# Roots of the norms on ScalarE in place of GpSimd, with new orders of work on four engines

**Profile.** The page is one execution under the profiler, slowest core; times in us unless marked ns, Lnnn a source line. Parts: engine busy times, 40 slices in busy tenths (PEclk is TensorE's granted clock), DMA queues, the critical chain, the costliest instruction groups (busy, mean ns, idle before and its releaser), DMA issues. The chain is left out here.

```text
span 417.4 us, 19436 instructions; the slowest of 8 cores (410.0 to 417.4 us)
## 1 busy us (share of the span) xinstructions
PE 357.4 (86%) x8504; PEld 260.6 (62%) x8504; DVE 247.5 (59%) x630; ACT 204.6 (49%) x398; POOL 254.6 (61%) x233
## 2 busy tenths in 40 slices
PE   1737779998889888989999998988998979879986
PEld 1422446766666656567657766676656767668874
DVE  3066487358945884685477646784167746374273
ACT  2293555456654665465545645555446532242421
POOL 3008538894889487955885578656685588774000
PEclk9997965999999999995999699978699586985999
DMA  7202020000090004000300030002000020000200
GB/s 212 90 0 104 3 67 5 2 4 4 5 312 22 4 5 131 2 5 4 131 2 4 5 127 6 3 5 68 2 2 4 5 68 2 28 5 4 101 2 13
DMA packets 5412, 16.32 MB, mean 39 GB/s; under 512 B 848, under 2 KB 1744, under 8 KB 4944
## 3 DMA queue, kind: packets, MB, share of 16 engines
q1 hardware_dynamic: 4464, 14.48, 10.5%
q10 hardware_dynamic: 864, 0.60, 0.6%
HBM read 14.94 MB, written 0.13 MB: 36 GB/s over the span
## 5 line engine op out<-in xcount | busy, mean ns | idle before, releaser
L369 POOL TENSOR_TENSOR kq<-kq,level_matrices 128x640 f32<-128x640 f32 x48 | 67.9, 1414 | 65.8 <-PE ps L516 63.3
L373 POOL TENSOR_TENSOR k<-k,level_matrices 128x512 f32<-128x512 f32 x48 | 59.1, 1230 | 0.0
L486 PE MATMUL ps<-xnT,wa 128*128 128x131 f32 (+1 forms) x128 | 42.7, 472 | 1.5 <-ACTq L979 1.5
L1312 DVE SCALAR_TENSOR_TENSOR v<-level_matrices,wb,v 128x511 f32<-128x511 f32 (+2 forms) x48 | 41.5, 917 | 1.2 <-ACT level_matrices L977 1.2
L1312 DVE SCALAR_TENSOR_TENSOR k<-level_matrices,wa,k 128x511 f32<-128x511 f32 (+2 forms) x48 | 36.7, 801 | 7.3 <-ACT level_matrices L977 5.9
L574 PEld LDWEIGHTS ps<-r_q,level_matrices 32*32 32x32 f32 x2048 | 24.6, 122 | 20.5 <-issue 12.4
L516 PEld LDWEIGHTS ps<-kq,k 128*32 128x32 f32 x2048 | 22.4, 117 | 17.5 <-issue 8.7
L349 POOL TENSOR_TENSOR kq<-k,a 128x1024 f32<-128x1024 f32 x8 | 19.0, 2370 | 23.3 <-ACT q L1012 23.3
L486 PE MATMUL ps<-xnT,wb 128*128 128x512 f32 x64 | 32.9, 639 | 0.0
L559 PE MATMUL ps<-t_q,level_matrices 32*32 32x16 f32 x2048 | 25.9, 187 | 8.0 <-DVE t_q L1405 7.9
L574 PE MATMUL ps<-r_q,level_matrices 32*32 32x16 f32 x2048 | 28.3, 192 | 4.8 <-ACT level_matrices L1096 2.6
(11 more groups left out here) (165 smaller groups left out, 847.5 us busy)
## 6 DMA issues: line engine op xcount, KB each, us to landing
wa<-in_rows_a SPq DMA_DIRECT2D x8, 652.0 KB, 6.2
wb<-in_rows_b SPq DMA_DIRECT2D x8, 392.0 KB, 3.1
wc<-in_o_w SPq DMA_DIRECT2D x8, 256.0 KB, 3.5
d<-in_w_gate SPq DMA_DIRECT2D x1, 1024.0 KB, 7.3
d<-in_w_up SPq DMA_DIRECT2D x1, 1024.0 KB, 10.0
level_matrices<-in_w_down SPq DMA_DIRECT2D x1, 1024.0 KB, 6.0
small<-in_small_w SPq DMA_DIRECT2D x1, 280.0 KB, 6.2
k_hat<-in_x SPq DMA_DIRECT2D x2, 128.0 KB, 3.3
```

Of the source, the lines that this page charges most:

```text
L369: pool.tensor_tensor(second, second, before[:, :, 0].unsqueeze(2).broadcast_to([P, n, run]), ALU.mult)\
L373: pool.tensor_tensor(first, first, keys_before.unsqueeze(3).broadcast_to([P, PAIR, SEQ >> l, run]), ALU.mult).then_inc(sem["scaled"], 1)
L486: last = pe.matmul(out, w[:, w_at:w_at + P], src[:, k, first:] if kts > 1 else src[:, :], start=(k == 0), stop=(k == kts - 1))
L1312: dve.scalar_tensor_tensor(y, x, taps[:, at:at + 1], y, ALU.mult, ALU.add)\
```

**Starting point.**

- time, median of 3 runs: 420.49 us (419.66 to 426.0)
- the profiled execution's own time: 419.23 us
- its span on the slowest core: 417.4 us (all cores 410.0 to 417.4)
- TensorE matmul busy: 357.4 us (86%)
- GpSimd busy: 254.6 us (61%)
- VectorE busy: 247.5 us (59%)
- ScalarE busy: 204.6 us (49%)
- function-table loads of ScalarE: 26, of which three for each pair, 1.28 us each
- mean granted TensorE clock of this core: 0.880

**Task.**

```python
q, k, v = (silu(short_conv(xn @ w, conv_w)) for each)      # four taps along time
g = xn @ f_w1 @ f_w2
gk = -exp(A_log) * softplus(g + dt_bias)
beta = sigmoid(xn @ b_w)
q = q * rsqrt(sum(q * q) + 1e-6) * Dk ** -0.5
k = k * rsqrt(sum(k * k) + 1e-6)
for t in range(T):                                          # per head, S is 128 x 128
    S = S * exp(gk[t])
    S = S + beta[t] * k[t] outer (v[t] - k[t] @ S)
    o[t] = q[t] @ S
o = o * rsqrt(mean(o * o) + 1e-5) * o_norm_w * sigmoid(gate)
attn = o @ o_w
ffn = fwht(silu(gate_proj) * up_proj) @ w_down, its input xn through fwht too
out = x + attn + ffn
```

**Modification.** For each pair, the ten values under the roots (two query columns, eight key columns) went through one power on GpSimd, with the exponent -0.5 for the queries and 0.5 for the keys. Now ScalarE takes the square root of all ten, after `x_out(m, 1)`, and VectorE takes the reciprocal of the two query columns in `query_factors`. The power for the output's norm stays on GpSimd, but stands ahead of the next pair's first scaling. All four compute engines get new orders: on ScalarE the copy and the squares of the output move to the start of `body`, and the decay's exponential stands right after its softplus; on TensorE the steps of the scan are mixed with other products in another way; on VectorE the factors, masks and taps are. The boundary between two rounds of `body` is set at another place in the cycle too, so part of the lines move without a new order. The fill is reordered in the same manner, which is not shown, and so is the drain, of which TensorE's part is shown.

```diff
@@ -326,12 +326,6 @@
             pool.wait_ge(sem["var"], 1)
             pool.tensor_tensor(rstd, var_eps, sb["powers"][:, 0:NCH], ALU.pow).then_inc(sem["rstd"], 1)
 
-            def root(g):
-                pool.wait_ge(sem["ss_step"], g + 1)
-                wait(pool, sem["vn_ready"], PAIR * (g - 1))
-                wait(pool, sem["rq_ready"], 2 * (g - 1))
-                pool.tensor_tensor(roots[g % 2], ss_e, both_roots, ALU.pow).then_inc(sem["root"], 1)
-
             def output_root(g):
                 pool.wait_ge(sem["norm_step"], 4 * g + 3)
                 pool.tensor_tensor(rr, ms, inv_root, ALU.pow).then_inc(sem["norm_root"], 1)
@@ -405,7 +399,6 @@
                 scale(0, 3)
                 scale(0, 4)
                 scale(0, 5)
-                root(0)
                 scale(0, 6)
                 spread_queries(0)
                 spread_blocks(0)
@@ -415,28 +408,29 @@
                 scale(1, 2)
                 scale(1, 3)
                 scale(1, 4)
+                scale(1, 5)
+                spread_queries(1)
+                scale(1, 6)
 
             def body(b, m, s, f):
                 if m is not None:
-                    scale(m, 5)
-                    root(m)
-                    spread_queries(m)
-                    scale(m, 6)
                     spread_blocks(m)
                     scale(m, 7)
+                if s is not None:
+                    output_root(s)
                 if b is not None:
                     first_scales(b)
-                if s is not None:
-                    output_root(s)
-                if b is not None:
                     scale(b, 1)
                     scale(b, 2)
                     scale(b, 3)
                     scale(b, 4)
+                    scale(b, 5)
+                    spread_queries(b)
+                    scale(b, 6)
 
             def last_steps():
 
-                output_root(LAST)
+                output_root(7)
 
             first_steps()
...
 
             def body(b, m, s, f):
-                if f is not None:
-                    scan_u(f, 2)
                 if s is not None:
                     r_product(s, 1)
                     project_v(s, 1)
@@ -817,23 +809,25 @@
                     scan_out(f, 2)
                 if s is not None:
                     x_product(s, 2)
+                    project_gate(s)
+                    r_product(s, 2)
                 if f is not None:
                     scan_state(f, 3)
+                if s is not None:
+                    scores(s, 4)
+                if f is not None:
                     scan_u(f, 3)
                 if s is not None:
-                    r_product(s, 2)
-                    project_gate(s)
-                    scores(s, 4)
                     x_product(s, 3)
-                if f is not None:
-                    scan_out(f, NCH - 1)
                 if m is not None:
                     sums_of_products(m)
                 if s is not None:
                     r_product(s, 3)
                     scores(s, 5)
                     turn_v(s, 0)
-                    turn_v(s, 1)
+                if f is not None:
+                    scan_out(f, NCH - 1)
+                if s is not None:
                     x_product(s, 4)
                 if b is not None:
                     project_g(b, 0)
@@ -841,81 +835,85 @@
                     r_product(s, 4)
                     scores(s, 6)
                     x_product(s, 5)
-                    r_product(s, 5)
                 if b is not None:
                     project_k(b, 0)
                 if s is not None:
+                    r_product(s, 5)
+                    turn_v(s, 1)
                     turn_half(s)
+                if b is not None:
+                    project_g(b, 1)
+                if s is not None:
                     x_half(s)
                     r_half(s)
                     turn_keys(s)
-                    scan_u(s, 0)
                 if f is not None:
                     turn_o(f)
-                if b is not None:
-                    project_g(b, 1)
+                if s is not None:
+                    scan_u(s, 0)
+                if m is not None:
+                    spread_c(m)
+                if s is not None:
+                    scan_out(s, 0)
                 if m is not None:
                     pair_scores(m)
                 if s is not None:
-                    scan_out(s, 0)
-                if m is not None:
-                    spread_c(m)
-                if s is not None:
                     scan_state(s, 1)
                 if m is not None:
                     scores(m, 1)
+                if s is not None:
+                    scan_u(s, 1)
                 if b is not None:
                     project_k(b, 1)
                 if m is not None:
                     project_v(m, 0)
                 if s is not None:
-                    scan_u(s, 1)
+                    scan_out(s, 1)
                 if m is not None:
                     scores(m, 2)
                     x_product(m, 1)
                 if s is not None:
-                    scan_out(s, 1)
+                    scan_state(s, 2)
                 if b is not None:
                     project_q(b)
-                if s is not None:
-                    scan_state(s, 2)
                 if f is not None:
                     out_product(f)
+                if s is not None:
+                    scan_u(s, 2)
 
             def last_steps():
 
+                scores(7, 3)
                 r_product(7, 1)
-                scores(7, 3)
                 project_v(7, 1)
-                scan_u(6, 2)
-                scores(7, 4)
                 scan_out(6, 2)
                 x_product(7, 2)
+                scores(7, 4)
+                project_gate(7)
                 scan_state(6, 3)
-                scan_u(6, 3)
-                project_gate(7)
+                r_product(7, 2)
                 scores(7, 5)
-                r_product(7, 2)
                 x_product(7, 3)
                 r_product(7, 3)
+                scan_u(6, 3)
                 x_product(7, 4)
+                r_product(LAST, 4)
                 turn_v(LAST, 0)
-                r_product(LAST, 4)
+                turn_v(LAST, 1)
+                scan_out(6, NCH - 1)
                 scores(LAST, 6)
-                turn_v(LAST, 1)
                 x_product(LAST, 5)
-                scan_out(6, NCH - 1)
                 r_product(LAST, 5)
+                ffn_rotate()
+                turn_half(LAST)
                 turn_keys(LAST)
-                turn_half(LAST)
                 x_half(LAST)
                 r_half(LAST)
-                ffn_rotate()
+                ffn_gate_up(0, 1)
                 scan_u(LAST, 0)
                 scan_out(LAST, 0)
-                ffn_gate_up(0, 1)
+                ffn_gate_up(2, 3)
                 scan_state(LAST, 1)
-                ffn_gate_up(2, 3)
                 scan_u(LAST, 1)
                 ffn_gate_up(4, 5)
                 scan_out(LAST, 1)
@@ -925,8 +923,8 @@
                 turn_o(LAST - 1)
                 scan_out(LAST, 2)
                 scan_state(LAST, 3)
+                out_product(LAST - 1)
                 scan_u(LAST, 3)
-                out_product(LAST - 1)
                 scan_out(LAST, NCH - 1)
                 ffn_turn_back()
@@ -1071,6 +1069,12 @@
                 wait(act, sem["out_ready"], g)
                 act.activation(oT[:, :], o_raw[:, :], ACT.Square).then_inc(sem["o_sq"], 1)
 
+            def root(g):
+                act.wait_ge(sem["ss_step"], g + 1)
+                wait(act, sem["vn_ready"], PAIR * (g - 1))
+                wait(act, sem["rq_ready"], 3 * (g - 1))
+                act.activation(roots[g % 2], ss_e, ACT.Sqrt).then_inc(sem["root"], 1)
+
             def at_out(g):
 
                 act.wait_ge(sem["scores_ready"], SC_PER_PAIR * g + LEVELS)
...
             def body(b, m, s, f):
-                if s is not None:
-                    v_out(s, 1)
-                    x_out(s, 2)
-                if m is not None:
-                    query_square(m)
-                    key_square(m)
                 if f is not None:
-                    u_out(f, 3)
-                if s is not None:
-                    gate(s)
-                    x_out(s, 3)
-                    silu("v", v_s, s)
-                if m is not None:
-                    decay_out(m)
+                    o_out(f)
                 if s is not None:
                     x_out(s, 4)
+                if f is not None:
+                    o_square(f)
                 if b is not None:
                     decay_softplus(b, 0)
                 if s is not None:
                     x_out(s, 5)
+                    quads_out(s)
                     at_out(s)
-                    quads_out(s)
-                if f is not None:
-                    o_out(f)
-                if s is not None:
                     t_out(s)
```

(201 more changed lines are left out.)

35 lines of the change are left out of this document (11 added, 24 removed).

**Forecast.** The prediction took TensorE to bound the kernel where most of the change acts. Its terms, 3 + 4 + 1.5 - 1 = 7.5 us, brought 420.5 us to 413, with a range of 404 to 421.

**Outcome.** Run time went up by 3.8%.

The changed kernel took 433.59 us (median of 4 runs, 432.77 to 437.48) against 423.25 us (419.66 to 431.23) for the kernel before (four runs, one more than in the table ahead of the prediction); the ratio is 1.038, with a 95% interval of 1.022 to 1.055. It is slower. All ratios compare only executions in which no die of four cores ran longer at a lower clock than the other, so they can differ from the quotient of two medians printed beside them (here 1.024).

A forecast was written before the change was run, and what follows sets the result against it.

The forecast's parts named there:

- the entry for the reordered middle of the kernel: Middle: output squares earlier on ScalarE and scan steps on TensorE set further from the copies they need, 4 us gained.
- TensorE bounds the middle, and 30 us of it is idle at most: Middle: TensorE busy 38.8 and 38.1 of 43 us a pair; reordering wins some 30 us at most over seven.
- GpSimd's power out of the chain: Key scaling for the next scores: taking GpSimd's 2.1 us power out of that chain gains 3 us.
- the fourth table load: ScalarE, each pair: the square root brings one more table load of 1.28 us; 1 us charged for later copies.
- The squares of the output earlier free VectorE: Middle: VectorE stood 32.5 us before this sum, so its transposes come earlier by a part; within the 4 us gain.
- The drain gives 1 to 2 us: Last 57 us, TensorE idle 9.7: first FFN products moved ahead of the last scan may give 1 to 2 us.
- the start about as much either way: Start of the kernel: a gain or loss of about 1 to 2 us.
- The way to the other side: Table load and root before u's copy, second power before first scaling: 1.5 us more a pair; slower by over 2%: 0.09.

**Why the prediction was wrong.**

The prediction was 413 us, a gain of 7.5 us; the change lost 3.8%. The step that failed is the entry for the reordered middle of the kernel, a gain of 4 us bounded by TensorE's idle time: the sum had no term for the start of the weight transfers, and put at nothing, without a reason, what the new orders would do to them. The main cause of the loss is when the next pairs' weights are transferred. The change moved VectorE's `gate` ahead of the masks of level 4, and SyncE starts 1.33 MB of weights when the gate is done (once with 2 MB of feed-forward weights among them). With that they lie over TensorE's short matmuls, and the blocks of its program come late: its idle time that no engine ends rose from a median of 6.1 to 23.3 us over the cores. With all the changed orders kept and the transfers alone held back until the masks of level 5 are done, the kernel took 422.39 us, ratio 1.000 (0.995 to 1.005). With the gate put back and the transfers started early all the same it took 432.85 us, ratio 1.026. Moving the gate early in the old order alone gave 441.19 us, ratio 1.055, more than the change itself.

The copy of each pair's keys to `k_hat` divides the time of a core. Medians over the eight cores of the profiled executions, in us:

| kernel | to the first copy | first to seventh | seventh to the end |
|---|---|---|---|
| before | 83.5 | 260.2 | 69.0 |
| the change | 87.3 | 268.6 | 70.7 |
| the change, gate put back late | 87.1 | 252.7 | 72.3 |
| the change, transfers alone held back | 86.8 | 255.8 | 70.9 |
| the change, gate late, transfers early | 86.7 | 264.5 | 70.6 |
| before, with the roots alone moved | 83.4 | 259.6 | 71.6 |

The early transfers act between the first copy and the seventh; the steps below are judged by these numbers.

- **TensorE bounds the middle, and 30 us of it is idle at most: right as a bound on the gain, wrong as a picture of the risk.** The sum asked what each wait on another engine could give back. It did not ask what could be added between two matmuls that wait for no engine. The kernel before already had 3.2 to 8.5 us of such idle time over its cores, the longest single one on the profiled core 1.45 us, between two like matmuls; that was the row to ask about.
- **GpSimd's power out of the chain gives 3 us, the fourth table load costs 1: wrong in the sign of their sum.** The roots alone moved in the old order gave a ratio of 1.010 (1.004 to 1.017). TensorE's wait for the scaled keys fell by 1.7 us, from 5.7 to 4.0, and in the table above 2.6 us are lost behind the seventh pair. Why was not isolated; the price of the table load is not shown by itself.
- **The squares of the output earlier free VectorE, and the middle gains 4 us: the gain was there, under a larger loss.** VectorE's wait for the squares went from 32.5 us to 0.5, and TensorE's waits for other engines fell by 6.5 us (medians of 54.2 and 47.7). Without the early transfers the stretch from the first copy to the seventh is 4.4 us (255.8) or 7.5 us (252.7) shorter than before; with them it is 8.4 us longer. How much of the gain is the squares' and how much the scan's was not isolated. As a whole these two kernels only draw level (ratios 1.000 and 1.002), because the fill and the drain take back what the middle wins.
- **The drain gives 1 to 2 us, the start about as much either way, counted as nothing: wrong in both.** Behind the seventh copy every kernel below the first row takes 1.6 to 3.3 us more than before. With the new orders the first copy comes 3.2 to 3.8 us later. At least a part of that is again a transfer over short matmuls, one that waits for no gate: with the later weights cut to a few columns the first copy came at 85.0 us and not at 87.3.
- **The way to the other side was named wrongly.** It was to be the table load and the root ahead of the copy of u, and the second power ahead of the first scaling. At its price of 10.5 us it would have given 423.5 us, short of the loss. All of that is still in the kernel with the gate late, at 1.002. What was missed is that VectorE's gate also releases a buffer, and with it the transfer of 1.33 MB.

A stall can cost more than its length. Behind one of 3.81 us, the changed kernel's four matmuls of a key projection took 3.78 us, against 1.98 us for the same four before (granted clock 1.00). TensorE's clock fell to its lower level, 1.2 GHz, after it stood, and stayed there for the next 7 us. Windows of the profile after, around that stall, with TensorE's granted clock as the third number from the end:

```profile
166.00:171.00 5.00, 1.19 (x67) 1.04 (x67) 0.13 (x2) 1.68 (x2) 0.00 (x0) 0.85 0.25 101
171.00:174.00 3.00, 3.00 (x52) 2.88 (x51) 1.28 (x4) 0.00 (x0) 2.60 (x2) 0.50 0.02 5
174.00:178.00 4.00, 4.00 (x18) 1.40 (x16) 1.51 (x3) 0.38 (x1) 4.00 (x5) 0.50 0.00 0
```

With the gate late the changed kernel stood for 0.54 us in the second pair's last scores, where the change stood for 5.46 us, and the key projection behind it took 1.98 us.

**What to carry to other kernels.**

An instruction that frees a buffer for a transfer is a trigger: before it is moved, ask at which point of the busiest engine's program the bytes will now travel. In this kernel large transfers were cheap when they started just ahead of long matmuls, and dear under hundreds of short ones; try the first, and hold them with a wait of their own where the engines' order would start them early. In a profile, idle time of a saturated engine that has no releaser, in the middle of a run of like instructions, is the sign; compare it with the DMA slices and the packets of the instruction queue before any wait between engines. Its sum is no measure of the loss by itself, since the clock behind a stall counts too.

**What the runs showed of the hardware.**

- With a transfer of 1.33 MB at up to 375 GB/s on the same DMA engines as the instruction queue's blocks of 16.4 KB, TensorE stood for up to 3.8 us in the changed kernel; with 3.3 MB in a row, the feed-forward weights in it, for 2.6 to 5.5 us. Begun 4 to 5 us later in TensorE's program, the same 3.3 MB cost 0.24 to 0.54 us at the same matmul on 13 of the 16 cores of the two kernels that start it late, nothing on one, and 1.35 and 1.91 us on the other two.
- Every one of 35 stalls over 1.5 us that no semaphore ends, on the eight cores of the changed kernel, ended 1.0 to 1.6 us after a packet of the instruction queue had landed. The packets took no longer beside a transfer than elsewhere (medians 0.95 and 1.12 us); they started later. How many blocks are held ahead was not measured.
- The load of ScalarE's table took 1283 ns in each of the 280 loads of the changed kernel's eight cores, and behind 264 of them the next activation started within 0.02 us of the end. The Trainium skill ("ScalarE: Activation LUTs", section "What ACT_TABLE_LOAD costs") has 1283 ns for the load, with which the trace agrees, and about 1380 ns more for a drain at each switch, of which these rows show nothing.
